# A four-layer graph network on one core: a bias moved to GpSimd, squares summed on VectorE, and new orders for all engines

## The chip, the cores and the metric

The kernel runs on one core of a Trainium2 chip. The metric is the device time of one execution in microseconds (us); the number given for a kernel is the median of its runs. Five engines work at the same time, each through its own list of instructions in order: TensorE (PE in the profile; PEld is its weight load), VectorE (DVE), ScalarE (ACT), GpSimd (POOL) and SyncE (SP, here only the issuer of DMAs). They wait for each other through semaphores.

## The reference

128 graphs of 64 nodes with 256 features pass through four layers; after each, x = layernorm(x + layer(x)) over the features.

```python
# layer 0: attention with 8 heads of 64
attn = softmax(q k^T * scale) * 0.33 + 0.33 * adj + 0.33 * exp(-adj)   # with the node mask
x = layernorm(x + (attn v) W_out + b_out)
# layer 1
x = layernorm(x + relu(concat(x, (adj x) / max(deg, 1e-6)) W^T))
# layer 2: two hypergraph convolutions, conv(h, W, b) = Dn * (H (Be * (H^T (h W^T)))) + b, H = (adj != 0)
h = layer_norm(relu(conv(x, W1, b1)), gamma, beta)      # over 512 hidden features
x = layernorm(x + conv(h, W2, b2) + x)
# layer 3
xg = x * sigmoid(deg * Wd + bd); QK = sigmoid(xg Wqk^T + bqk)
s = (QK QK^T / 16) * adj;  a = s / (sum(s) + 1e-6)
x = layernorm(x + relu((a xg) Wl^T + bl + xg Wr^T))
```

The second bias is b2 in layer 2. The sums of squares are those of the 512 hidden features, for the variance of layer_norm. The hidden features after relu are the relu rows.

## The kernel before, in words

The 128 graphs are cut into 16 groups of 8 graphs: 4 tiles of 128 rows, two graphs to a tile. Four streams work on four groups at once: N (load x transposed, split it, q and k), A (attention, layer 0), B (layers 1 and 2) and D (layer 3). In round r, N works on group r, A on r-1, B on r-2, D on r-3. There are 19 rounds, r = 0 to 18; rounds 3 to 15 have all four streams (the last 12 of these are a loop on each engine).

Within a round each engine walks a list written out by hand, `PE_ORDER`, `ACT_ORDER`, `DVE_ORDER`, `POOL_ORDER`: triples of stream, step and index. A step of one name has its part on several engines: `up` on TensorE is the product, `up` on ScalarE the relu out of the bank. The lists alone set what stands behind what; semaphores count finished parts.

TensorE writes into eight banks of PSUM. Which bank a step fills is worked out from `PE_ORDER`: streams N and A take banks 0 to 3 in turn, B and D banks 4 to 7. `filled` is the wait for a bank to be written, `emptied` the wait for what the bank held before to be read.

Large products are made of three matmuls (`product`, L1028 to L1030): each operand is split into a high part that TensorE multiplies in one pass and a low part, the difference; high x high, high x low and low x high are added. The high part is a copy on ScalarE (names `_hi`), the low part a subtraction on VectorE or GpSimd (`_lo`). Products of one step are 6 matmuls of 512 columns (k, q, v, y1, qk, y3, up), 12 of 258 columns (down) or 24 of 256 (out0). Other steps are plain fp32 matmuls or transposes.

The steps that the change touches, in stream B:

- `hid_hi` (ScalarE, L640) and `hid_lo` (VectorE, L924) split the relu rows r, four 128x512 chunks, for `down`. `hid_lo` is `tensor_tensor(r - hT_hi)`. `sq` (ScalarE, L645) squares a chunk in place, `sqsum` (GpSimd, L497) adds chunks 1 to 3 to chunk 0.
- `stat` (TensorE, L1253): four matmuls of the summed squares with a column of ones give the sum over features as one column per tile; VectorE turns it into `msq` (L930). GpSimd's four `mean_h` (L504 to L511) make 1/deviation per tile from it, and VectorE's `evict` (L936) scales the products of `down` with it into yw.
- `hyper` (TensorE): `both` (L1141), one bf16 matmul of three parts of b2 against rows of ones, then two fp32 matmuls on top (L1263). VectorE's `hyper` (L952) adds twice x2, the output of layer 1. The parts of b2 are made in the opening by VectorE (`bias_parts`, L723 to L728), and `identb` and `ones3` at its very start (L689, L690).
- `spread` (TensorE, L1206) reads x2 and is the last reader of it before `hyper`. `agg3` on GpSimd is `inv_root` (L474, L477) of layer 3; `soft` on GpSimd (L536, L541) scales the attention rows and adds adjacency terms, after which `turnp` (L1111) transposes them; ScalarE's `turnp` copies them out for `pv` (L1133), which fills two banks at once. `shift` takes the row maximum (VectorE, L828) and subtracts it (L830), and its ScalarE part is the exponential (L602). `split_low` (GpSimd, L529) makes the low part of x transposed, for k and q of the next round's A group. `mask` on GpSimd (L465) adds b_out to x (128x1024). `mean_h` on ScalarE (L650) squares the mean column of `down`.

## Time and profile before

| | |
|---|---|
| time, median of 3 runs | 1182.01 us (1181.52 to 1182.07) |
| profiled execution | 1182.41 us, span 1180.6 us, mean granted clock 0.987 |
| TensorE busy | 1120.3 us (95%) |
| weight loads busy | 943.5 us (80%) |
| VectorE busy | 918.0 us (78%) |
| ScalarE busy | 597.3 us (51%) |
| GpSimd busy | 572.8 us (49%) |
| DMA | 37.38 MB, mean 32 GB/s |

Busy time is the sum over instructions of one engine without overlaps counted twice. TensorE's matmuls are pipelined: a matmul shown with 0.28 us starts 0.12 us after the one before it, so a step is measured from start to start. "[0.37 <-DVE oT_lo L716]" behind an instruction means that the engine was idle for 0.37 us before it, ended by VectorE's instruction of line 716 that wrote oT_lo. In groups, "x12" says that so many instructions of one line are merged.

### The profile page before, as it was taken

The page shows a single profiled execution, that of the slowest core. Times are in us where ns is not written, and L with a number is a line of the kernel's source. Part 1 is how long each engine was busy: PE and PEld are TensorE (multiplying, and loading weights), DVE is VectorE, ACT ScalarE, POOL GpSimd, SP SyncE. Part 2 cuts the span into 40 slices and gives each one's busy share as a digit, 9 for nine tenths or more (in the row PEclk, how much of TensorE's full clock was granted, in tenths as well). Part 3 has the DMA queues.
Part 4 walks back from the last instruction along what each step waited for, and adds up shares of the span by engine and source line. Part 5 has one row for each costly group of instructions (what it writes and reads, how often), then busy time and mean ns, then how long its engine had stood idle before and what let it go on. Part 6 is the DMA issues. An engine that isn't in the chain of part 4 may idle for free.

```text
span 1180.6 us, 29009 instructions
## 1 busy us (share of the span) xinstructions
PE 1120.3 (95%) x10320; PEld 943.5 (80%) x10320; DVE 918.0 (78%) x2223; ACT 597.3 (51%) x1266; POOL 572.8 (49%) x732
## 2 busy tenths in 40 slices
...
DMA packets 53327, 37.38 MB, mean 32 GB/s; under 512 B 28381, under 2 KB 48166, under 8 KB 53286
## 3 DMA queue, kind: packets, MB, share of 16 engines
...
q14 instruction: 15, 0.12, 0.0%
...
## 4 chain that ended last, share of the span: by engine, by line
PE 67%; POOL 10%; issue 9%; DVE 8%; ACT 5%; DMA 0%; POOLq 0%; SPq 0%; DVEq 0%; ACTq 0%
PE bank L1028 16%; PE bank L1030 15%; PE bank L1029 15%; POOL r L497 5%; PE bank L1133 3%; PE bank L1168 2%; PE bank L1225 2%; ACT v L597 2%; PE bank L1111 2%; PE bank L1263 2%; DVE oT_lo L716 2%; POOL prob L541 2%; PE bank L1289 1%; PE bank L1098 1%; POOL prob L536 1%
## 5 line engine op out<-in xcount | busy, mean ns | idle before, releaser
L536 POOL TENSOR_TENSOR prob<-prob,srec 128x512 f32<-128x512 f32 x64 | 71.6, 1118 | 143.9 <-DVE srec L838 143.9
L474 POOL TENSOR_SCALAR var<-mv 128x2 f32<-128x2 f32 x128 | 29.0, 227 | 209.1 <-DVE mv L786 209.1
L793 DVE TENSOR_SCALAR x<-x,mv,rstd 128x256 f32<-128x256 f32 x256 | 119.2, 522 | 3.8 <-POOL rstd L477 3.3
L597 ACT ACTIVATE v<-bank 64x256 f32<-64x256 f32 x256 | 96.6, 377 | 17.7 <-PE bank L1030 15.4
L484 POOL TENSOR_TENSOR bhT<-hT,be 128x512 f32<-128x512 f32 x16 | 18.3, 1144 | 168.3 <-PE bank L1177 168.3
L782 DVE BATCH_NORM_STATS2 stats<-x 128x6 f32<-128x256 f32 x256 | 96.4, 418 | 4.4
L477 POOL TENSOR_TENSOR rstd<-var,negh 128x2 f32<-128x2 f32 x128 | 91.2, 712 | 10.7
L541 POOL TENSOR_TENSOR prob<-prob,mix 128x512 f32<-128x512 f32 x64 | 86.8, 1356 | 6.0 <-POOL prob L536 1.9
L924 DVE TENSOR_TENSOR hT_lo<-r,hT_hi 128x512 fp32r<-128x512 f32 x64 | 69.8, 1091 | 22.4 <-ACT hT_hi L640 22.2
L1028 PE MATMUL bank<-wo_hi,oT_hi 128*128 128x256 f32 x256 | 74.6, 291 | 8.9 <-DVE oT_lo L716 8.9
L1028 PE MATMUL bank<-w_hi,hT_hi 128*128 128x258 f32 x256 | 75.8, 296 | 2.7 <-DVE hT_lo L924 2.1
L585 ACT ACTIVATE qT<-bank 128x512 f32<-128x512 f32 x64 | 38.4, 600 | 78.9 <-PE bank L1030 78.9
L585 ACT ACTIVATE kT<-bank 128x512 f32<-128x512 f32 x64 | 38.2, 598 | 78.9 <-PE bank L1030 78.9
L497 POOL TENSOR_TENSOR r<-r 128x512 f32<-128x512 f32 x48 | 67.1, 1398 | 21.4 <-ACT r L645 18.4
L585 ACT ACTIVATE yl<-bank 128x256 f32<-128x256 f32 x64 | 24.7, 386 | 103.0 <-PE bank L1030 102.7
L1030 PE MATMUL bank<-wo_hi,oT_lo 128*128 128x256 f32 x256 | 73.1, 285 | 0.0
L1029 PE MATMUL bank<-wo_lo,oT_hi 128*128 128x256 f32 x256 | 73.0, 285 | 0.0
L1029 PE MATMUL bank<-w_lo,hT_hi 128*128 128x258 f32 x256 | 72.4, 283 | 0.0
L1030 PE MATMUL bank<-w_hi,hT_lo 128*128 128x258 f32 x256 | 72.1, 282 | 0.0
L1028 PE MATMUL bank<-xT_hi,wk_hi 128*128 128x512 f32 x128 | 56.6, 443 | 14.3 <-DVE wk_lo L696 13.5
L585 ACT ACTIVATE pT<-bank 128x512 f32<-128x512 f32 x64 | 34.8, 595 | 60.8 <-PE bank L1111 60.8
L845 DVE TENSOR_TENSOR x<-bank,xin 128x512 f32<-128x512 f32 x32 | 22.1, 691 | 50.8 <-PE bank L1030 50.8
...
## 6 DMA issues: line engine op xcount, KB each, us to landing
...
```

The costliest lines, as they stand in the source:

```text
L477: pool.tensor_tensor(rstd[layer][:, lo:hi], var[layer][:, lo:hi], negh[:, lo:hi], ALU.pow).then_inc(SEM[f"rstd{n}"], 1)
L497: pool.tensor_tensor(r[:, 0, :], r[:, 0, :], r[:, i, :], ALU.add).then_inc(SEM["sqsum"], 1)
L536: pool.tensor_tensor(rows_of(u), rows_of(u), srec[:, k, :].rearrange("p (h a) -> p h a", a=1) .broadcast_to([P, 2 * HP, N]), ALU.mult).the ...
L541: pool.tensor_tensor(u, u, mix[:, t:t + 2, :].rearrange("p t (a n) -> p t a n", a=1) .broadcast_to([P, 2, HP, N]), ALU.add).then_inc(SEM[" ...
L585: act.activation(dst, src[:, part], func, **kw).then_inc(SEM[ready], 1)
L597: ins = act.activation(v[e * N:(e + 1) * N, i, gr, :, :], src[gr * N:(gr + 1) * N, e], ACT.Copy)
L782: dve.bn_stats(stats[layer][:, t, :], src[:, t, :]).then_inc(SEM[f"stats{n}"], 1)
L793: ins = dve.tensor_scalar(x[:, t, :], x[:, t, :], mv[layer][:, t, 0:1], rstd[layer][:, t:t + 1], ALU.subtract, ALU.mult)
L924: dve.tensor_tensor(hT[1][:, i, :], r[:, i, :], hT[0][:, i, :].bitcast(F32), ALU.subtract).then_inc(SEM["hT_lo"], 1)
L1028: pe.matmul(out_ap, l[0], rr[0], start=(fresh and j == 0), stop=False, skip_group_check=not fresh)
L1029: pe.matmul(out_ap, l[0], rr[1], start=False, stop=False, skip_group_check=not fresh)
L1030: ins = pe.matmul(out_ap, l[1], rr[0], start=False, stop=(last and j == len(pairs) - 1), skip_group_check=not fresh)
```

## The change

The bias b2 leaves TensorE. Half of it is kept in `b2h`, broadcast over all partitions, and GpSimd adds it to x2 in place in a new step `plus_b2`, after `spread` has read x2; `hyper` on VectorE doubles x2 as before, so that the whole bias is in, and waits for the new semaphore. `both`, `ones3`, `identb`, `bias_parts`, one DMA and one memset go. `stat` on TensorE transposes the summed squares, and VectorE adds them up along the row and scales the sum. `hid_lo` becomes a `scalar_tensor_tensor` with a factor of 1. All four orders are new, and the banks stand in a table instead of being dealt out; the counts of `filled` and `emptied` are made from it for each round. ("B", "pv", 3) at the head of the new TensorE list issues nothing: it only says that this bank counts as filled one round later in the table. The first turn1 of the first group waits for six split weights.

```diff
 PE_ORDER = [
-    ("A", "k", 1), ("B", "turn1", 0), ("B", "turn1", 1), ("A", "k", 2), ("D", "turn3", 0), ("D", "turn3", 1),
-    ("A", "mixmat", 0), ("B", "y1", 0), ("D", "qk", 0), ("B", "y1", 1), ("B", "graph_b", 0), ("B", "y1", 2),
-    ("B", "agg", 0), ("B", "y1", 3), ("D", "qk", 1), ("B", "graph_c", 0), ("B", "agg", 1), ("A", "k", 3),
-    ("D", "y3", 0), ("A", "score", 0), ("D", "sim", 0), ("A", "v", 0), ("D", "y3", 1), ("D", "y3", 2),
-    ("D", "agg3", 0), ("D", "y3", 3), ("D", "agg3", 1), ("B", "graph_d", 0), ("A", "v", 1), ("D", "agg3", 2),
-    ("D", "agg3", 3), ("B", "spread", 0), ("B", "spread", 1), ("A", "v", 2), ("B", "up", 0), ("B", "up", 1),
-    ("B", "up", 2), ("B", "up", 3), ("A", "score", 1), ("A", "v", 3), ("B", "down", 0), ("B", "down", 1),
-    ("B", "stat", 0), ("A", "turnp", 0), ("A", "turnp", 1), ("B", "down", 2), ("A", "pv", 0), ("B", "down", 3),
-    ("A", "out0", 0), ("A", "pv", 1), ("A", "turnp", 2), ("A", "turnp", 3), ("B", "hyper", 0), ("A", "pv", 2),
-    ("B", "hyper", 1), ("N", "k", 0), ("A", "pv", 3), ("N", "q", 0), ("A", "out0", 1), ("N", "q", 1), ("N", "q", 2),
+    ("B", "pv", 3), ("B", "turn1", 0), ("A", "k", 1), ("B", "turn1", 1), ("D", "turn3", 0), ("A", "k", 2),
+    ("D", "turn3", 1), ("B", "y1", 0), ("D", "qk", 0), ("B", "y1", 1), ("A", "mixmat", 0), ("B", "graph_b", 0),
+    ("B", "y1", 2), ("B", "agg", 0), ("B", "y1", 3), ("D", "qk", 1), ("B", "graph_c", 0), ("A", "k", 3),
+    ("B", "agg", 1), ("D", "y3", 0), ("B", "graph_d", 0), ("A", "score", 0), ("D", "sim", 0), ("A", "v", 0),
+    ("D", "y3", 1), ("A", "v", 1), ("D", "agg3", 0), ("D", "y3", 2), ("D", "agg3", 1), ("D", "y3", 3),
+    ("B", "spread", 0), ("B", "spread", 1), ("D", "agg3", 2), ("A", "v", 2), ("D", "agg3", 3), ("B", "up", 0),
+    ("B", "up", 1), ("B", "up", 2), ("B", "up", 3), ("A", "score", 1), ("A", "v", 3), ("A", "turnp", 0),
+    ("B", "down", 0), ("A", "turnp", 1), ("B", "down", 1), ("A", "pv", 0), ("B", "stat", 0), ("B", "down", 2),
+    ("B", "down", 3), ("A", "out0", 0), ("A", "turnp", 2), ("A", "turnp", 3), ("A", "pv", 1), ("B", "hyper", 0),
+    ("A", "pv", 2), ("B", "hyper", 1), ("N", "k", 0), ("A", "out0", 1), ("N", "q", 0), ("N", "q", 1), ("N", "q", 2),
     ("N", "q", 3),
 ]
 ACT_ORDER = [
-    ("A", "mixmat", 0), ("A", "k", 1), ("B", "turn1", 0), ("B", "turn1", 1), ("D", "turn3", 0), ("D", "turn3", 1),
-    ("B", "graph_a", 0), ("B", "y1", 0), ("D", "qk", 0), ("A", "k", 2), ("B", "y1", 1), ("B", "y1", 2),
-    ("B", "y1", 3), ("D", "qk", 1), ("A", "k", 3), ("D", "y3", 0), ("D", "y3", 1), ("A", "shift", 0), ("D", "y3", 2),
-    ("A", "v", 0), ("D", "y3", 3), ("B", "graph_d", 0), ("A", "shift", 1), ("A", "v", 1), ("B", "spread", 0),
-    ("B", "spread", 1), ("A", "v", 2), ("B", "up", 0), ("B", "hid_hi", 0), ("B", "up", 1), ("B", "hid_hi", 1),
-    ("B", "up", 2), ("B", "sq", 0), ("B", "hid_hi", 2), ("B", "up", 3), ("B", "sq", 1), ("B", "hid_hi", 3),
-    ("B", "sq", 2), ("B", "sq", 3), ("B", "mean_h", 0), ("A", "shift", 2), ("B", "mean_h", 1), ("A", "shift", 3),
-    ("A", "turnp", 0), ("A", "turnp", 1), ("A", "v", 3), ("A", "pv", 0), ("A", "pv", 1), ("B", "mean_h", 2),
-    ("B", "mean_h", 3), ("N", "split", 0), ("A", "turnp", 2), ("A", "turnp", 3), ("A", "pv", 2), ("A", "pv", 3),
-    ("N", "k", 0), ("N", "q", 0), ("N", "q", 1), ("B", "hyper", 0), ("N", "q", 2), ("B", "hyper", 1), ("N", "q", 3),
+    ("B", "turn1", 0), ("A", "k", 1), ("B", "turn1", 1), ("D", "turn3", 0), ("A", "k", 2), ("D", "turn3", 1),
+    ("A", "mixmat", 0), ("B", "graph_a", 0), ("B", "y1", 0), ("D", "qk", 0), ("B", "y1", 1), ("B", "y1", 2),
+    ("B", "y1", 3), ("A", "k", 3), ("D", "qk", 1), ("D", "y3", 0), ("B", "graph_d", 0), ("A", "v", 0),
+    ("A", "shift", 0), ("D", "y3", 1), ("A", "v", 1), ("D", "y3", 2), ("D", "y3", 3), ("A", "shift", 1),
+    ("B", "spread", 0), ("B", "spread", 1), ("A", "v", 2), ("B", "up", 0), ("B", "hid_hi", 0), ("B", "up", 1),
+    ("B", "hid_hi", 1), ("B", "up", 2), ("B", "sq", 0), ("B", "hid_hi", 2), ("B", "sq", 1), ("B", "up", 3),
+    ("B", "hid_hi", 3), ("B", "sq", 2), ("B", "sq", 3), ("A", "shift", 2), ("B", "mean_h", 0), ("A", "shift", 3),
+    ("A", "turnp", 0), ("A", "turnp", 1), ("A", "v", 3), ("A", "pv", 0), ("B", "mean_h", 1), ("A", "pv", 1),
+    ("B", "mean_h", 2), ("N", "split", 0), ("B", "mean_h", 3), ("A", "turnp", 2), ("A", "turnp", 3), ("A", "pv", 2),
+    ("A", "pv", 3), ("B", "hyper", 0), ("N", "q", 0), ("N", "k", 0), ("B", "hyper", 1), ("N", "q", 1), ("N", "q", 2),
+    ("N", "q", 3),
 ]
 DVE_ORDER = [
-    ("A", "mask", 0), ("B", "turn1", 0), ("B", "turn1", 1), ("D", "turn3", 0), ("D", "turn3", 1), ("B", "graph_a", 0),
+    ("B", "turn1", 0), ("B", "turn1", 1), ("D", "turn3", 0), ("A", "mask", 0), ("D", "turn3", 1), ("B", "graph_a", 0),
     ("D", "qk", 0), ("A", "mixmat", 0), ("B", "graph_b", 0), ("B", "agg", 0), ("B", "graph_c", 0), ("D", "qk", 1),
-    ("B", "agg", 1), ("D", "y3", 0), ("A", "shift", 0), ("A", "shift", 1), ("D", "sim", 0), ("B", "scale1", 0),
-    ("D", "y3", 1), ("A", "soft", 0), ("D", "y3", 2), ("D", "agg3", 0), ("D", "y3", 3), ("D", "agg3", 1),
-    ("D", "agg3", 2), ("B", "spread", 0), ("B", "spread", 1), ("D", "agg3", 3), ("A", "soft", 1), ("B", "hid_lo", 0),
-    ("B", "hid_lo", 1), ("B", "hid_lo", 2), ("B", "hid_lo", 3), ("A", "shift", 2), ("A", "shift", 3),
-    ("B", "stat", 0), ("D", "scale3", 0), ("A", "soft", 2), ("B", "evict", 0), ("A", "soft", 3), ("A", "pv", 0),
-    ("A", "pv", 1), ("B", "evict", 1), ("A", "norm0", 0), ("B", "evict", 2), ("B", "evict", 3), ("B", "hyper", 0),
-    ("A", "pv", 2), ("A", "pv", 3), ("B", "hyper", 1), ("A", "scale0", 0), ("A", "norm0", 1), ("B", "gated", 0),
+    ("B", "agg", 1), ("D", "y3", 0), ("A", "shift", 0), ("D", "sim", 0), ("B", "scale1", 0), ("A", "shift", 1),
+    ("D", "y3", 1), ("A", "soft", 0), ("D", "agg3", 0), ("D", "y3", 2), ("D", "agg3", 1), ("D", "y3", 3),
+    ("B", "spread", 0), ("B", "spread", 1), ("D", "agg3", 2), ("D", "agg3", 3), ("A", "soft", 1), ("B", "hid_lo", 0),
+    ("B", "hid_lo", 1), ("B", "hid_lo", 2), ("A", "shift", 2), ("B", "hid_lo", 3), ("A", "shift", 3),
+    ("A", "soft", 2), ("A", "soft", 3), ("A", "pv", 0), ("B", "stat", 0), ("A", "pv", 1), ("D", "scale3", 0),
+    ("B", "evict", 0), ("B", "evict", 1), ("B", "evict", 2), ("B", "evict", 3), ("A", "norm0", 0), ("A", "pv", 2),
+    ("A", "pv", 3), ("B", "hyper", 0), ("B", "hyper", 1), ("A", "norm0", 1), ("A", "scale0", 0), ("B", "gated", 0),
     ("A", "scale0", 1), ("B", "gated", 1),
 ]
 POOL_ORDER = [
-    ("B", "graph_b", 0), ("B", "agg", 0), ("B", "agg", 1), ("A", "mask", 0), ("A", "soft", 0), ("D", "agg3", 1),
-    ("A", "soft", 1), ("B", "sqsum", 1), ("B", "sqsum", 2), ("B", "sqsum", 3), ("D", "agg3", 3), ("B", "mean_h", 0),
-    ("B", "mean_h", 1), ("A", "soft", 2), ("A", "soft", 3), ("B", "mean_h", 2), ("B", "mean_h", 3),
-    ("N", "split_low", 0), ("A", "norm0", 0), ("B", "gate", 0), ("B", "hyper", 0), ("B", "hyper", 1),
-    ("A", "norm0", 1),
+    ("B", "graph_b", 0), ("B", "agg", 0), ("A", "mask", 0), ("B", "agg", 1), ("A", "soft", 0), ("B", "plus_b2", 0),
+    ("D", "agg3", 1), ("D", "agg3", 3), ("A", "soft", 1), ("B", "sqsum", 1), ("B", "sqsum", 2), ("B", "sqsum", 3),
+    ("A", "soft", 2), ("A", "soft", 3), ("B", "mean_h", 0), ("B", "mean_h", 1), ("B", "mean_h", 2),
+    ("B", "mean_h", 3), ("N", "split_low", 0), ("B", "gate", 0), ("A", "norm0", 0), ("B", "hyper", 0),
+    ("B", "hyper", 1), ("A", "norm0", 1),
 ]
```

```diff
+BANKS = {
+    "k": (1, 5, 2, 1), "turn1": (6, 3), "turn3": (4, 7), "mixmat": (0,), "y1": (5, 4, 1, 2), "qk": (2, 4),
+    "cnt": (7,), "agg": (4, 3), "sym": (6,), "y3": (7, 5, 0, 6), "s_even": (4, 2), "s_odd": (2, 0), "sim": (0,),
+    "v": (3, 1, 5, 6), "agg3": (4, 2, 4, 2), "gT": (6,), "spread": (3, 0), "up": (3, 6, 5, 7), "down": (3, 2, 0, 7),
+    "stat": (7,), "pT": (5, 1, 3, 6), "oT": (1, 4, 6, 5), "out0": (1, 4), "hyper": (2, 3), "q": (6, 0, 2, 3),
+}
...
+            def plus_b2(g, i):
+
+                if isinstance(g, int) and g == 0:
+                    pool.wait_ge(bias_in, 16 * 8)
+                    pool.tensor_scalar(b2h[:, :], b2h[:, :], 0.5, None, ALU.mult).then_inc(half_ready, 1)
+                    pool.wait_ge(half_ready, 1)
+                pool.wait_ge(*filled("spread", 1, g))
+                pool.tensor_tensor(xl[1][:, :, :], xl[1][:, :, :],
+                                   b2h[:, :].rearrange("p (a d) -> p a d", a=1).broadcast_to([P, T, D]),
+                                   ALU.add).then_inc(SEM["x2b_ready"], 1)
...
-            dve.wait_ge(early_in, 16 * 3)
-            dve.tensor_copy(identb[:, :], ident[:, :]).then_inc(setup_dve, 1)
-            dve.tensor_copy(ones3[:, :], onesf).then_inc(setup_dve, 1)
-            done[0] = 2
+            dve.wait_ge(early_in, 16 * 2)
...
-                    bias_parts(b2row[:, 0:D], 0, D)
...
-                dve.tensor_tensor(hT[1][:, i, :], r[:, i, :], hT[0][:, i, :].bitcast(F32),
-                                  ALU.subtract).then_inc(SEM["hT_lo"], 1)
+                dve.scalar_tensor_tensor(out=hT[1][:, i, :], in0=r[:, i, :], scalar=1.0, in1=hT[0][:, i, :].bitcast(F32),
+                                         op0=ALU.mult, op1=ALU.subtract).then_inc(SEM["hT_lo"], 1)
...
-                dve.tensor_scalar(msq[:, :], bank_of("stat", 0)[:, 0:T], 1.0 / HID, EPS_LN, ALU.mult,
-                                  ALU.add).then_inc(SEM["msq_ready"], 1)
+                dve.tensor_reduce(hsum[:, :], bank_of("stat", 0)[:, :].rearrange("p (t n) -> p t n", t=T), AX.X,
+                                  ALU.add).then_inc(SEM["hsum_ready"], 1)
+                dve.wait_ge(*count("hsum_ready", g, 1))
+                dve.tensor_scalar(msq[:, :], hsum[:, :], 1.0 / HID, EPS_LN, ALU.mult, ALU.add).then_inc(SEM["msq_ready"], 1)
...
-                dve.wait_ge(*count("x2_ready", g, 2))
+                dve.wait_ge(*count("x2b_ready", g, 1))
...
+                if isinstance(g, int) and g == 0 and name == "turn1" and i == 0:
+                    pe.wait_ge(weights_ready, 6)
...
-                    ins = pe.matmul(bank_of("stat", 0)[:, t:t + 1], r[:, 0, t * P:(t + 1) * P], one[:, 0:1],
-                                    start=True, stop=True)
+                    ins = pe.transpose(bank_of("stat", 0)[:, t * P:(t + 1) * P], r[:, 0, t * P:(t + 1) * P], ident[:, :])
...
-                both(dst, 0)
                 for k in range(2):
-                    ins = pe.matmul(dst[:, k * D:(k + 1) * D], gT[:, 2 * i + k, :], yw[:, 2 * i + k, :], start=False,
-                                    stop=(k == 1), skip_group_check=True)
+                    ins = pe.matmul(dst[:, k * D:(k + 1) * D], gT[:, 2 * i + k, :], yw[:, 2 * i + k, :], start=True, stop=True)
```

## Rows read from the trace of the kernel before

**Rows 1.** Busy time by stretch, core 0: stretch, length, busy us by engine, granted clock, DMA

```profile
540.00:610.00 70.00, 69.39 (x650) 58.67 (x649) 56.34 (x137) 37.26 (x80) 36.18 (x46) 1.00 0.10 30
```

**Rows 2.** Timeline of TensorE, graph_d in rounds 3 and 16: start, length, instruction

```profile
157.31 0.60 PE L1195 MATMUL bank<-ident,hT 128*128 128x128 f32 x4
...
1061.43 0.60 PE L1195 MATMUL bank<-ident,hT 128*128 128x128 f32 x4
```

**Rows 3.** Timeline of TensorE, tail of a full round

```profile
587.32 0.50 PE L1028 MATMUL bank<-wv_hi,xT_hi 128*128 128x512 f32 x1
...
588.81 0.28 PE L1028 MATMUL bank<-w_hi,hT_hi 128*128 128x258 f32 x1
...
591.59 0.28 PE L1030 MATMUL bank<-w_hi,hT_lo 128*128 128x258 f32 x1
592.04 1.02 PE L1253 MATMUL bank<-one,r 128*128 128x1 f32 x8 [0.18 <-POOL r L497]
592.93 1.07 PE L1111 MATMUL bank<-ident,prob 128*128 128x128 f32 x8
593.75 0.36 PE L1028 MATMUL bank<-w_hi,hT_hi 128*128 128x258 f32 x1
...
598.55 0.39 PE L1028 MATMUL bank<-wo_hi,oT_hi 128*128 128x256 f32 x1 [0.37 <-DVE oT_lo L716]
...
602.38 0.38 PE L1141 MATMUL bank<-bias,ones 96*128 96x512 bf16 x1
602.60 1.03 PE L1263 MATMUL bank<-yw,gT 128*128 128x256 f32 x4
...
606.03 0.49 PE L1028 MATMUL bank<-xT_hi,wk_hi 128*128 128x512 f32 x1
```

**Rows 4.** Timeline of VectorE, first half of shift 2

```profile
589.30 0.68 DVE L828 TENSOR_REDUCE smax<-bank 128x8 f32<-128x512 f32 x1
```

**Rows 5.** One line's instructions (ns min/median/max): hid_lo, and a scalar form

```profile
L924 DVE TENSOR_TENSOR hT_lo<-r,hT_hi x64: 639/1224/1377, 96.8 to 1136.6; 128x512 fp32r<-128x512 f32 x64
...
L999 DVE SCALAR_TENSOR_TENSOR x<-yr,x x32: 691/692/693, 158.7 to 1174.4; 128x512 f32<-128x512 f32 x32
```

**Rows 6.** Timeline of ScalarE, the copies of turnp 0 and 1

```profile
593.60 1.09 ACT L585 ACTIVATE pT<-bank 128x512 f32<-128x512 f32 x2 [0.91 <-PE bank L1111]
```

**Rows 7.** Timeline of all engines in the opening

```profile
19.67 0.47 DVE L801 SCALAR_TENSOR_TENSOR mi<-masks,mcst 72x256 bf16<-72x256 uint8 x1
...
19.98 2.43 POOL L465 TENSOR_TENSOR xin<-xin,bout 128x1024 f32<-128x1024 f32 x1 [8.49 <-DMA xin<-in_x]
20.07 2.63 DVE L801 SCALAR_TENSOR_TENSOR mj<-masks,mcst 72x256 bf16<-72x256 uint8 x1
```

**Rows 8.** Timeline of GpSimd, tail of a full round

```profile
587.53 4.37 POOL L497 TENSOR_TENSOR r<-r 128x512 f32<-128x512 f32 x3 [0.47 <-ACT r L645]
...
594.96 0.19 POOL L504 TENSOR_TENSOR var<-msq,mean 128x1 f32<-128x1 f32 x1
...
596.20 1.04 POOL L536 TENSOR_TENSOR prob<-prob,srec 128x512 f32<-128x512 f32 x1
...
598.57 1.04 POOL L536 TENSOR_TENSOR prob<-prob,srec 128x512 f32<-128x512 f32 x1
...
603.39 2.51 POOL L529 TENSOR_TENSOR xT_lo<-xTin,xT_hi 128x512 fp32r<-128x512 f32 x2
```

**Rows 9.** Timeline of VectorE, opening

```profile
9.94 0.41 DVE L689 CAST identb<-ident 128x128 bf16<-128x128 f32 x1 [9.94 <-DMA gT<-in_ones_c]
...
11.50 0.68 DVE L695 CAST wk_hi<-r 128x1024 fp32r<-128x1024 f32 x1
...
66.81 0.28 DVE L723 CAST bias<-bhT 1x256 bf16<-1x256 f32 x1
...
68.97 0.22 DVE L723 CAST row0p<-gT 128x64 bf16<-128x64 f32 x1
```

**Rows 10.** Timeline of TensorE, opening

```profile
71.42 0.28 PE L1046 MATMUL bank<-mj,mi 8*128 8x128 bf16 x2 [3.19 <-DVE mj L801]
```

141 lines of the change are left out of this document (61 added, 80 removed).

## The prediction

> **What bounds the kernel now.** I read the stretches of time first. In a middle stretch of 70.00 us TensorE is busy for 69.39 us at full granted clock (1.00, the 2.4 GHz level), VectorE for 56.34, GpSimd for 36.18 [rows 1]. So a full round ends when TensorE has done its list, and a microsecond is won there only by taking work or a stall off TensorE. The timeline of TensorE gives the round: graph_d starts at 157.31 and, 13 rounds later, at 1061.43, so a round is 69.55 us, and 13 rounds (r = 3 to 15) make 904 of the 1180.6 us [rows 2]. Then I walked one round step by step; a step's length is the start of the next step less its own. Two stalls stand there: stat starts 0.45 us after the last matmul of down ahead of it, where down's 24 start 0.12 apart (588.81 to 591.59, 23 steps), so 0.33 lost; out0 0 waits 0.37 for oT_lo [rows 3]. The rest of the idle time is in the rounds that open and close the program.
>
> **The change on TensorE, per full round.** (1) The bias matmul ahead of each hyper: 602.38 to 602.60, 0.22 us, two per round: -0.44. (2) stat: eight passes with a one-column operand take 592.04 to 592.93, 0.89 us. Four transposes replace them; the eight of turnp 0 and 1 take 592.93 to 593.75, 0.82, so four take 0.41: -0.48. (3) stat now stands behind turnp 0, down 1 and pv 0, and between pv 0 and out0 0 there are now stat and two downs, 3.3 us, instead of one down: I let both stalls go, -0.70; what is late next is worked out below. (4) The order breaks the long runs of split products oftener: by my count 17 blocks of other work between them instead of 13. The first matmul behind a block takes 0.36 instead of 0.28 (593.75 against 588.81), so four more cost about 0.3; what a step costs on the way into a block varies about as much, so I take +0.15. All from [rows 3]. Without any new wait: 69.55 - 0.44 - 0.48 - 0.70 + 0.15 = 68.1; a second addition, step by step over the new list, gave 67.6. I take 67.9.
>
> **The new wait.** I looked for the first place where TensorE runs ahead of the others. It is pv 0, which needs the copies of both turnp blocks out of the banks. ScalarE makes them behind the exponential of shift 3, and VectorE's new order puts hid_lo 3 between shift 2 and shift 3. From the end of score 1 (587.32 in the round shown, where v 3 begins): VectorE is free about 0.3 later (hid_lo 2, by my addition of its list), shift 2 takes twice 0.68 [rows 4] (the subtraction as long as the maximum), hid_lo 3 1.22 [rows 5], shift 3 another 1.36, the exponential as long as one of the two copies, 0.55, the copies 1.09 [rows 6], hops about 0.1: 6.0 us. TensorE reaches pv 0 after v 3 (587.32 to 588.81, 1.49), turnp 0 and 1 (0.82) and two downs of 1.45 with 0.08 behind each transpose block: 5.4 us. So it waits 0.6 to 0.7, taken as 0.7, and the round is 67.9 + 0.7 = 68.6: 0.95 less than before, 12.4 us over 13 rounds. Bounds: nothing waits (67.9), or a wait and 1.0 more somewhere else (69.6).
>
> **The scalar form of hid_lo.** As a plain subtraction it takes 0.64 us at least, 1.22 in the median, 1.38 at most. A 128x512 scalar form with two SBUF operands (L999) takes 0.69 each time [rows 5]. None of these that I found lay beside a long GpSimd instruction, so the trace bounds the new hid_lo by 0.69 and 1.22. The nearest row decides for the slow end: mj is a scalar form with two SBUF operands, and beside GpSimd's 2.43 us addition it took 2.63 us, where its twin mi just before took 0.47 [rows 7]. The new order still has soft 1 and the sums of squares on GpSimd while hid_lo runs, so I take 1.22, no gain. The Trainium skill, "SBUF — State Buffer", section "Who interferes with whom", says the same of the instruction's operands and not of its kind: with two SBUF inputs VectorE contends with a GpSimd instruction that reads SBUF. By that rule the edit is worth nothing beside GpSimd; by the rows of 0.69 alone each hid_lo would be 0.53 shorter.
>
> **GpSimd's new bias.** It is a 128x1024 addition like the one of 2.43 us [rows 7]. It waits for TensorE's spread 1 and lies in front of both inv_root steps of agg3 and of soft 1. GpSimd has 34 of 70 us free [rows 1], and soft 1 cannot start before VectorE's agg3 3 and its own sum, 3 us after the addition has ended by my addition of VectorE's list. So I cost it at nothing; uncovered it costs 2.43 per round. Next is the line that ends at k 0, which needs both split_low: from the end of score 1, hid_lo 3 is done at 2.9, the square another 0.55, sqsum 3 1.46 (a third of 4.37), soft 2 and 3 twice 2.37, four mean_h at 1.24, split_low 2.51 [rows 6, 8]: 17.2 us. TensorE reached k 0 18.71 after that point (587.32 to 606.03) and will reach it after 18.71 - 0.44 - 0.48 - 0.70 = 17.1, or 17.8 with the wait at pv 0 [rows 3]. So the line is covered by 0.6 us behind that wait, and without the wait it would be 0.1 late itself.
>
> **The other additions.** VectorE's stat gets a reduction of 128x512 from a bank, 0.68 [rows 4], and a small instruction. evict needs it, but the four mean_h stand behind soft 3 now, so it is off the path; uncovered, in the last rounds, it costs 0.7 and the shorter stat and hyper give 0.9 back: nothing. The waits on banks that I checked in the new list have 0.3 us or more each.
>
> **The opening.** VectorE starts at 9.94 when the ones have landed; casting identity and ones takes until 11.50. Both go: -1.6, or 0 if the weights land only then. The three parts of the bias take 66.81 to 68.97 on VectorE: -2.2 [rows 9]. TensorE is idle there for 3.19 us until mj [rows 10], and in the new order y1 does not stand behind mixmat, so another 1.2 of this stall can go. Sum -5, bounds -2 and -8 (another bank for oT frees TensorE from an earlier wait too).
>
> **The sum.** 12.4 (full rounds) + 5 (opening) + 1.8 (the removed TensorE work, 0.92, in rounds 2 and 16) = 19.2. Against the profiled execution (1182.41 us with its 1180.6 span) this gives 1163.2; that execution is 0.4 above the median shown, 1182.01, so I forecast 1163. Its own range, from a wait at pv 0 of 0.4 to 1.1 and the opening's bounds, is 1155 to 1171.
>
> **Rivals.** *A: the scalar form does escape* (0.69 for each hid_lo). For it: the even 0.69 rows; against: mj. Then shift 3 and the line to k 0 come 0.5 earlier, the wait nearly goes, the round is 67.9 to 68.0: another 0.65 x 13 = 8.5 less, 1154. The skill's rule named above speaks against this one. *B: the stalls come back elsewhere.* VectorE's low parts of spread end only about 0.8 us ahead of up 0 by my addition; if its list runs 1.7 later, TensorE waits 0.9 there and the round is back at 69.5. Only the opening and rounds 2 and 16 are won: 1182 - 6.8 = 1175. For it: VectorE is busy 80% of a round. *C: slower, through GpSimd's line.* Place: soft 1, now behind the new addition and two inv_root steps instead of one. Behind it the three sums (4.37) could end about 0.6 before the last square allows, by my addition, and k 0 has 0.6 of cover; so soft 1 may be 1.2 late free of charge, and each microsecond beyond is one per round. It eats the whole gain from 1.2 + 0.95 + 6.8/13 = 2.7 us late; at 3.2 the round is 70.6 and the time 1182 + 13.6 - 6.8 = 1189. Against it: GpSimd is half idle. *D: no change*: opening gain small and the round near 69.4: 1182 - 2 - 2 = about 1180.
>
> **Chances.** Forecast 0.57, A 0.17, B 0.13, C 0.08, D 0.05. A measurement of this kernel tells 0.2%, 2.4 us, from no change. Faster: 0.57 + 0.17 + 0.13 = 0.87; within 0.2%: 0.05; slower: 0.08. The range of 8 in 10 takes the forecast, most of A and most of B: 1152 to 1175.
>
> **What would show it.** The start-to-start time of graph_d: 68.6 for the forecast, 67.9 for A, 69.5 for B, over 70 for C. Four transposes of stat in 0.4 us; no matmul ahead of hyper. A wait of pv 0 on the copies of pT, some 0.7 per round: if it is missing, the chain through hid_lo 3 was sized wrong; if k 0 waits on split_low instead, GpSimd's line leads. hid_lo's median 1.2 (forecast) or 0.69 (A). The first y1 near 67, where before even mixmat stood at 71.42. The forecast is wrong if TensorE is no longer busy about 99% of a middle stretch.

## The result and the profile after

The changed kernel takes 1173.15 us (median of 5 runs, 1167.77 to 1175.73), the kernel before 1182.01 (1181.34 to 1182.56): ratio 0.991, 95% interval [0.9895, 0.993]. It is faster, inside the range, by 8.9 us where 19 were forecast. The profiled execution took 1173.15 us, its span 1171.4.

The same stretch as in [rows 1], of the kernel after, from the view of busy time by stretch:

```profile
540.00:610.00 70.00, 68.08 (x639) 57.48 (x639) 56.46 (x138) 37.04 (x79) 37.74 (x46) 1.00 0.09 27
```

TensorE is busy for 68.08 us of 70, not for 69.39: it has less to do and waits more. The prediction called itself wrong if the 99% went, and it did. The timeline of TensorE has graph_d of rounds 3 and 16 [rows 2] here:

```profile
141.93 0.60 PE L1198 MATMUL bank<-ident,hT 128*128 128x128 f32 x4
...
1047.70 0.60 PE L1198 MATMUL bank<-ident,hT 128*128 128x128 f32 x4
```

That is 905.8 us for 13 rounds, 69.67 each, against 69.55 before and 68.6 forecast. The loop, which was to give 12.4 us, gave nothing. To see where the 8.9 came from, I cut both timelines at the start of the last matmul of q 3 in each round:

| stretch | before | after | difference |
|---|---|---|---|
| start, to the first cut | 22.18 | 21.86 | -0.3 |
| round 1 | 42.05 | 42.20 | +0.2 |
| round 2 | 64.56 | 58.60 | -6.0 |
| 13 full rounds | 904.35 | 905.74 | +1.4 |
| the rest, to the end of the span | 147.5 | 143.0 | -4.5 |

Opening and closing gave 10.6, the loop took 1.4 back. The waits of TensorE, from the view of waits (who waits, for whom: us in total, times, longest):

```profile
PE bank L1142 <- ACT pT L600: 13.0, 15, 0.9
PE bank L1037 <- DVE hT_lo L931: 7.9, 10, 1.1
PE bank L1142 <- issue: 2.7, 12, 0.2
```

The first is pv 0 behind ScalarE's copies, the wait that was forecast. The second was not forecast: down 0 waits for hid_lo's last part. The rounds come in two kinds: eight of about 70.1 us with both waits, four of 69.15 with the first alone, and round 3 of 68.12 with neither. The tail of a round of the first kind, from the timeline of TensorE, against [rows 3]:

```profile
516.61 0.39 PE L1037 MATMUL bank<-w_hi,hT_hi 128*128 128x258 f32 x1 [0.78 <-DVE hT_lo L931]
...
520.05 1.16 PE L1142 MATMUL bank<-pT,v 64*64 64x64 f32 x64 [0.92 <-ACT pT L600]
521.14 0.66 PE L1256 MATMUL bank<-ident,r 128*128 128x128 f32 x4
521.55 0.37 PE L1037 MATMUL bank<-w_hi,hT_hi 128*128 128x258 f32 x1
...
528.51 1.03 PE L1264 MATMUL bank<-yw,gT 128*128 128x256 f32 x4
529.76 1.16 PE L1142 MATMUL bank<-pT,v 64*64 64x64 f32 x64 [0.22 <-issue]
530.85 1.13 PE L1264 MATMUL bank<-yw,gT 128*128 128x256 f32 x4
531.63 0.59 PE L1037 MATMUL bank<-xT_hi,wk_hi 128*128 128x512 f32 x1
```

stat's four transposes take 0.41 (521.14 to 521.55), as forecast. No bias matmul stands ahead of hyper, but behind the first hyper TensorE now idles 0.22, and the profile shows nothing that it waits for.

What makes the two kinds of round is one meeting of VectorE and GpSimd. The second sum of squares (GpSimd) and hid_lo 3 (VectorE) in a round of 70.1, and then in two of 69.15, from the timelines of the two engines:

```profile
514.73 1.28 POOL L512 TENSOR_TENSOR r<-r 128x512 f32<-128x512 f32 x1
514.75 1.81 DVE L931 SCALAR_TENSOR_TENSOR hT_lo<-r,hT_hi 128x512 fp32r<-128x512 f32 x1
...
655.02 1.85 POOL L512 TENSOR_TENSOR r<-r 128x512 f32<-128x512 f32 x1
655.02 0.68 DVE L931 SCALAR_TENSOR_TENSOR hT_lo<-r,hT_hi 128x512 fp32r<-128x512 f32 x1
...
724.14 1.84 POOL L512 TENSOR_TENSOR r<-r 128x512 f32<-128x512 f32 x1
724.16 0.68 DVE L931 SCALAR_TENSOR_TENSOR hT_lo<-r,hT_hi 128x512 fp32r<-128x512 f32 x1
```

In the long round hid_lo 3 takes 1.81 and the sum its 1.28; in the short ones hid_lo 3 takes 0.68 and the sum 1.85. The one that loses stands still for most of the other's time. It is a near tie, and the recorded start does not name the winner: GpSimd stands first in both kinds, by 0.016 to 0.019 us in the eight long rounds and by 0.007 to 0.014 in the four short ones. In round 3 hid_lo 3 is 0.055 ahead and takes 0.68 too. The tie also fits the spread of the runs: 1167.8 to 1175.7 is 8 us, eight rounds won or lost at 0.98 each; rounds were counted in the profiled run alone.

The Trainium skill, "SBUF — State Buffer", section "Who interferes with whom", says that issue order and not the shape of the operation decides who blocks. The first pair agrees: GpSimd, 0.02 ahead, keeps its 1.28. In the others VectorE keeps its 0.68 although GpSimd's recorded start is no later, so the record does not show who issued first there.

The opening, against [rows 7, 9, 10], timelines of GpSimd, VectorE and TensorE of the kernel after:

```profile
9.51 2.93 POOL L544 TENSOR_TENSOR xT_lo<-xTin,xT_hi 128x512 fp32r<-128x512 f32 x2 [7.07 <-ACT xT_hi L595]
10.57 0.75 DVE L707 CAST wk_hi<-r 128x1024 fp32r<-128x1024 f32 x1 [10.57 <-DMA ident<-in_ident_c]
11.36 2.17 DVE L708 TENSOR_TENSOR wk_lo<-r,wk_hi 128x1024 fp32r<-128x1024 f32 x1
13.62 0.77 PE L1037 MATMUL bank<-xT_hi,wk_hi 128*128 128x512 f32 x1 [13.62 <-DVE wk_lo L708]
...
67.95 0.39 PE L1037 MATMUL bank<-wm_hi,hT_hi 128*128 128x512 f32 x1
...
70.84 0.28 PE L1055 MATMUL bank<-mj,mi 8*128 8x128 bf16 x2
```

VectorE casts the weights 0.9 us earlier, but wk_lo now lies beside GpSimd's 2.93 us and takes 2.17, so the first matmul starts where it did (13.54 before). The first y1 is at 67.95 (forecast: near 67), and the 3.19 us stall ahead of mixmat is gone.

With the stall went a stretch of lower clock behind it. In the kernel before, after TensorE had been idle for these 3.19 us, the granted clock was 0.50, the 1.2 GHz level, and the matmuls of y1 start 0.43 apart; from 75.83 on they start 0.23 apart. Its busy time by stretch and its timeline of TensorE:

```profile
72.30:75.70 3.40, 3.40 (x9) 2.62 (x9) 2.92 (x11) 1.45 (x4) 0.00 (x0) 0.50 0.02 5
```

```profile
72.50 0.63 PE L1029 MATMUL bank<-wm_lo,hT_hi 128*128 128x512 f32 x1
72.93 0.63 PE L1030 MATMUL bank<-wm_hi,hT_lo 128*128 128x512 f32 x1
...
75.83 0.40 PE L1028 MATMUL bank<-wm_hi,hT_hi 128*128 128x512 f32 x1
76.07 0.40 PE L1029 MATMUL bank<-wm_lo,hT_hi 128*128 128x512 f32 x1
```

Nine of these matmuls take 3.72 us (72.11 to 75.83) where 0.23 each would be 2.1, so the lower clock cost about 1.6, an estimate from these rows. Over the whole of round 2 the granted clock is 0.97 in the kernel before and 1.00 in the changed one.

### The profile page after: what moved, and what is told of

Read it like the earlier page. It is cut to its first block, busy times and chain, and to the rows that moved or that the text cites. A ratio compares the mean times of both kernels' runs of the same rounds, so it can differ in the third digit from the quotient of the medians.

```text
span 1171.4 us, 29058 instructions
## 1 busy us (share of the span) xinstructions
PE 1106.3 (94%) x10224; PEld 931.3 (80%) x10224; DVE 924.3 (79%) x2231; ACT 595.3 (51%) x1266; POOL 611.8 (52%) x748
## 4 chain that ended last, share of the span: by engine, by line
PE 61%; DVE 23%; issue 10%; ACT 3%; POOL 1%; DMA 1%; DVEq 0%; ACTq 0%; SPq 0%; POOLq 0%
PE bank L1037 16%; PE bank L1039 15%; PE bank L1038 15%; DVE hT_lo L931 4%; PE bank L1142 3%; DVE smax L835 3%; PE bank L1171 3%; PE bank L1264 2%; DVE x L1008 2%; DVE x L800 2%; PE bank L1228 1%; DVE stats L789 1%; ACT pT L600 1%; PE bank L1120 1%; DVE yr L990 1%
## 5 line engine op out<-in xcount | busy, mean ns | idle before, releaser
L551 POOL TENSOR_TENSOR prob<-prob,srec 128x512 f32<-128x512 f32 x64 | 68.2, 1066 | 92.7 <-DVE srec L845 91.8
L800 DVE TENSOR_SCALAR x<-x,mv,rstd 128x256 f32<-128x256 f32 x256 | 88.0, 405 | 3.3 <-POOL rstd L481 2.8
L1037 PE MATMUL bank<-w_hi,hT_hi 128*128 128x258 f32 x256 | 79.1, 309 | 7.9 <-DVE hT_lo L931 7.9
L931 DVE SCALAR_TENSOR_TENSOR hT_lo<-r,hT_hi 128x512 fp32r<-128x512 f32 x64 | 78.8, 1264 | 5.2 <-ACT hT_hi L655 5.2
L512 POOL TENSOR_TENSOR r<-r 128x512 f32<-128x512 f32 x48 | 72.2, 1504 | 14.8 <-ACT r L660 12.5
L728 DVE TENSOR_TENSOR oT_lo<-bank,oT_hi 128x512 fp32r<-128x512 f32 x64 | 42.4, 685 | 42.4 <-ACT oT_hi L623 42.1
L1039 PE MATMUL bank<-w_hi,hT_lo 128*128 128x258 f32 x256 | 72.3, 282 | 0.0
L728 DVE TENSOR_TENSOR hT_lo<-bank,hT_hi 128x512 fp32r<-128x512 f32 x64 | 42.9, 690 | 32.5 <-ACT hT_hi L600 32.4
```

The costliest lines, as they stand in the source:

```text
L512: pool.tensor_tensor(r[:, 0, :], r[:, 0, :], r[:, i, :], ALU.add).then_inc(SEM["sqsum"], 1)
L728: dve.tensor_tensor(lo, src, hi.bitcast(F32), ALU.subtract).then_inc(SEM[f"{name}_lo"], 1)
L800: ins = dve.tensor_scalar(x[:, t, :], x[:, t, :], mv[layer][:, t, 0:1], rstd[layer][:, t:t + 1], ALU.subtract, ALU.mult)
L931: dve.scalar_tensor_tensor(out=hT[1][:, i, :], in0=r[:, i, :], scalar=1.0, in1=hT[0][:, i, :].bitcast(F32), op0=ALU.mult, op1=ALU.subtract ...
L1037: pe.matmul(out_ap, l[0], rr[0], start=(fresh and j == 0), stop=False, skip_group_check=not fresh)
L1039: ins = pe.matmul(out_ap, l[1], rr[0], start=False, stop=(last and j == len(pairs) - 1), skip_group_check=not fresh)
```

## Experiments

My theory: the edits do take work off TensorE, but the new orders open waits that eat it (down 0 by the meeting above, pv 0 by ScalarE's copies), and GpSimd's line to k 0 is nearly as long as TensorE's, so that work saved ahead of k 0 is not saved time. Rival: the edited operations are worth nothing, or cost. Each ratio below is to the kernel before as measured beside that run (its medians lie between 1181.5 and 1183.5), with the 95% interval.

**The orders without the edits.** From the kernel after, the three operations put back:

```diff
-  pe.transpose(bank_of("stat", 0)[:, t * P:(t + 1) * P], r[:, 0, t * P:(t + 1) * P], ident[:, :])
+  pe.matmul(bank_of("stat", 0)[:, t:t + 1], r[:, 0, t * P:(t + 1) * P], one[:, 0:1], ...)
+  both(dst, 0)                          # bias ahead of each hyper
-  dve.scalar_tensor_tensor(out=hT[1]...  # hid_lo
+  dve.tensor_tensor(hT[1]...
```

> The changed kernel's orders, banks and bookkeeping with the three old operations: bias matmul ahead of each hyper, stat as eight one-column passes, hid_lo as a plain subtraction. Theory (the operations save TensorE 0.9 us a round, and the new orders open two waits that eat it): TensorE gets its 0.44 + 0.48 us a round back, so rounds of about 71.0 where down 0 waits for hT_lo and 70.0 where only pv 0 waits; over 13 rounds some +12 us on the changed kernel, and the three parts of the bias return to the opening (+2): about 1187. Rival (the orders carry the gain, the operations none): 1173, rounds as in the changed kernel.

Measured: 1174.62 us, 0.9934 [0.9915, 0.9953]. The theory said 1187, the rival 1173: the rival's number came. Nearly the whole gain belongs to the orders. Its waits, from the view of waits:

```profile
PE bank L1142 <- ACT pT L594: 12.1, 15, 0.9
PE bank L1037 <- DVE hT_lo L933: 4.4, 6, 1.1
```

The same two waits, and the same two kinds of round: 69.2 and 70.3, against 69.15 and 70.1 with the edits (four of the 13 are long in this profiled run, eight in the changed kernel's, so only rounds of one kind are compared). As long as these waits stand, the three edits are worth 0.1 to 0.2 us a round, not 0.92. The plain hid_lo has the same durations as the scalar form, 0.68 in the short rounds and 1.81 in the long ones: the form makes no difference. Against the kernel before, the orders alone give 2.1 in round 2 and 3.6 behind the last cut.

**The edits without the orders.** In the kernel before, with its own orders, the bias on GpSimd alone, stat alone, and both:

```diff
-    ("A", "soft", 0), ("D", "agg3", 1),
+    ("A", "soft", 0), ("B", "plus_b2", 0), ("D", "agg3", 1),     # and both() and the bias parts go
...
-    pe.matmul(bank_of("stat", 0)[:, t:t + 1], ...)               # stat by transposes
+    pe.transpose(bank_of("stat", 0)[:, t * P:(t + 1) * P], ...)
```

> The kernel before with its own orders; only the second bias moves to GpSimd (its addition stands behind soft 0), the bias matmuls and the three parts of the bias go. Theory: TensorE's work sets the round, so -0.44 x 15 = -6.6 and about -2.2 to -3 in the opening: 1172 to 1173, rounds of 69.1. Rival (GpSimd's line to k 0, whose split_low ended 0.13 us ahead of k 0 in the kernel before, is the second bound): what TensorE saves behind score 1 is waited for at k 0, and a 2.4 us addition ahead of it makes it worse: rounds of 69.5 or more, 1179 or slower.

> The kernel before with its own orders; only stat changes: four transposes instead of eight one-column passes, and VectorE adds them up (0.68 us) ahead of the mean square. Theory (GpSimd's line to k 0 as second bound): the mean square comes 0.3 to 0.7 later, so mean_h and split_low on GpSimd do too, TensorE waits at k 0, and the saved 0.48 is lost with some more: rounds of 69.6 to 69.9, 1182 to 1187. Rival (TensorE alone sets the round): 69.07, about -7: 1175.

> The kernel before with its own orders and both edits that take work off TensorE (second bias on GpSimd, stat by transposes). Theory (GpSimd's line to k 0): TensorE arrives 0.9 us earlier at k 0 and waits there for split_low, rounds of 69.6 to 70, and only the opening is won: 1179 to 1184. Rival (TensorE alone): rounds of 68.6, 1182 - 12 - 2.5 = about 1167, which is below the changed kernel: then the new orders only cost.

Measured: bias 1180.15 us, 0.998 [0.9968, 0.9991], rounds of 69.8; stat 1184.57, 1.0013 [1.0002, 1.0024], rounds of 69.86; both 1185.36, 1.0028 [1.0018, 1.0038], rounds of 70.18. With 0.92 us less work on TensorE the round is 0.6 longer. The waits at k 0, which the view of the kernel before does not list, one line from each of the three views of waits:

```profile
PE bank L1025 <- POOL xT_lo L534: 5.3, 12, 0.5
```

```profile
PE bank L1031 <- POOL xT_lo L530: 5.8, 12, 0.5
```

```profile
PE bank L1028 <- POOL xT_lo L535: 7.8, 14, 0.6
PE bank L1111 <- POOL prob L547: 4.0, 12, 0.4
```

This is GpSimd's line. In the kernel before split_low ended 0.13 ahead of k 0 ([rows 3, 8]: 603.39 + 2.51 = 605.90 against 606.03). I took that for a small margin, and it is none: the same 0.13 lies between the two where k 0 plainly waits, as in the timelines of GpSimd and TensorE of the run of both edits (602.58 + 2.51 = 605.09 against 605.22):

```profile
602.58 2.51 POOL L535 TENSOR_TENSOR xT_lo<-xTin,xT_hi 128x512 fp32r<-128x512 f32 x2
605.22 0.49 PE L1028 MATMUL bank<-xT_hi,wk_hi 128*128 128x512 f32 x1 [0.58 <-POOL xT_lo L535]
```

So k 0 stood behind GpSimd's line in the kernel before already. For the bias alone this line was the rival in what I expected, and the rival's numbers came; for stat alone the theory's came. Both edits together came out worse than the theory: 70.18 and 1185.4 for its 69.6 to 70 and 1179 to 1184. The bias alone gains its 4.0 us in round 2 and gives 2.2 back over the 13 rounds.

**That line made shorter.** The same kernel of both edits, and GpSimd makes mean_h for two tiles at once (i is 1 and 3 only, and the maximum and the power go alike):

```diff
-    pool.tensor_tensor(var[4][:, i:i + 1], msq[:, i:i + 1], mean2[:, i:i + 1], ALU.subtract)
+    pool.tensor_tensor(var[4][:, i - 1:i + 1], msq[:, i - 1:i + 1], mean2[:, i - 1:i + 1], ALU.subtract)
```

> The kernel before with its own orders, the second bias on GpSimd and stat by transposes (as in the run of both edits), and GpSimd makes mean_h for two tiles at once: its line to k 0 is some 2 us shorter. Theory (that line kept both edits from paying): k 0 no longer waits, rounds of 69.0 to 69.3 instead of 70.18, 1168 to 1173. Rival (the edits cost on VectorE's or TensorE's side): rounds of 70, 1183 or slower.

Measured: 1166.45 us, 0.9877 [0.9861, 0.9894]; rounds of 68.74, 1.44 below the run without it; the wait of k 0 on xT_lo is gone from the view. That is a little better than the theory's 69.0 to 69.3. So it was GpSimd's line that kept both edits from paying: with it out of the way the kernel before with both edits, in its own orders, takes 15 us less. The pairs of mean_h without the two edits were not run. Busy time of that kernel in the middle stretch:

```profile
540.00:610.00 70.00, 69.25 (x649) 58.74 (x647) 56.57 (x139) 37.36 (x80) 37.13 (x40) 1.00 0.09 28
```

**The meeting of hid_lo 3 and the second sum.** From the kernel after, first with the sums cut to one column:

```diff
-    pool.tensor_tensor(r[:, 0, :], r[:, 0, :], r[:, i, :], ALU.add)
+    pool.tensor_tensor(r[:, 0, 0:1], r[:, 0, 0:1], r[:, i, 0:1], ALU.add)
```

> The changed kernel with GpSimd's three sums of squares cut to one column each (that part of the sums is left out), so that no GpSimd instruction reads SBUF while hid_lo 3 runs. Theory (who starts first of hid_lo 3 and the second sum decides between the two kinds of round): hid_lo 3 takes 0.68 in every round, the wait of down 0 on hT_lo is gone in all of them, the wait of pv 0 on ScalarE's copies stays near 0.8, and k 0 finds split_low done: all rounds alike at about 69.0, 1162 to 1164. Rival (the wait of down 0 comes from ScalarE's or VectorE's list and not from the sums): two kinds of round stay, 70.1 among them, about 1170.

Measured: 1164.11 us, 0.9835 [0.9804, 0.9866]; rounds 4 to 15 all within 0.05 of 69.0 (round 3 at 68.1). hid_lo 3 takes 0.68 in all 13. The line of all four hid_lo in this kernel (ns, min/median/max) and its wait at pv 0:

```profile
L931 DVE SCALAR_TENSOR_TENSOR hT_lo<-r,hT_hi x64: 639/693/2045, 90.2 to 1118.3; 128x512 fp32r<-128x512 f32 x64
```

```profile
PE bank L1142 <- ACT pT L600: 12.5, 15, 0.9
```

In the kernel after the median is 1533. One kind of round is left and the wait at pv 0 stays: as the theory has it. The runs still lie 3.9 us apart (1161.81 to 1165.72), so the tie is not the whole of a spread. Then with the whole sums, the second of them waiting for hid_lo 3:

```diff
+    if i == 2:
+        pool.wait_ge(*count("hT_lo", g, HC))
```

> The changed kernel, but GpSimd's second sum of squares waits until hid_lo 3 is written, so that hid_lo 3 always runs alone. Theory (the tie makes the slow rounds): hid_lo 3 takes 0.68 in every round, the second sum ends where it ended in the rounds of 69.1, down 0 never waits: all 13 rounds at 69.1 to 69.2, the time 13 - 5 = 8 rounds x 0.98 below the profiled run of the changed kernel, 1163 to 1166, and runs close together. Rival (the later second sum makes GpSimd's line to k 0 late): k 0 waits more, rounds of 69.5 and over, 1169 or slower.

Measured: 1172.22 us (1170.55 to 1173.08), 0.9928 [0.9911, 0.9944]; rounds 4 to 15 at 69.5 to 69.6. hid_lo 3 takes 0.68 in all 13 rounds, and the wait of down 0 is gone from the loop. The round is 0.4 longer than the theory's 69.1: GpSimd loses that time, and from pv 0 to k 1 of the next round it is 22.55 us instead of 22.17. The meeting is shown to make the two kinds of round; that a later second sum costs at k 0 was the rival's point, and the time is the rival's.

**Moving hid_lo 3 and the copies.** In the kernel after, VectorE's hid_lo 3 ahead of shift 2; then ScalarE's copies of turnp ahead of shift 3 as well; then mean_h by pairs on top:

```diff
-    ("A", "shift", 2), ("B", "hid_lo", 3), ("A", "shift", 3),                      # VectorE
+    ("B", "hid_lo", 3), ("A", "shift", 2), ("A", "shift", 3),
...
-    ("A", "shift", 3), ("A", "turnp", 0), ("A", "turnp", 1),                       # ScalarE
+    ("A", "turnp", 0), ("A", "turnp", 1), ("A", "shift", 3),
```

> The changed kernel with VectorE's hid_lo 3 ahead of shift 2 instead of behind it. Theory: hid_lo 3 leaves the place where it meets GpSimd's second sum, down 0's wait goes, and the wait of pv 0 stays near 0.8, as shift 3 ends where it ended: rounds of 69.1, about 1164. Rival (the collision only moves on to another pair of instructions, and shift 3 ends later): pv 0 waits 1.6 or more, rounds of 70 and over, 1173 or slower.

> As the one with hid_lo 3 ahead of shift 2, and ScalarE copies both blocks of turnp ahead of shift 3's exponential. Theory (GpSimd's line to k 0 is the next bound): the wait of pv 0 goes too, TensorE reaches k 0 some 0.8 earlier and waits there for split_low: rounds of 69.0, no better than with the one move, about 1163. Rival (GpSimd's line moves forward with hid_lo 3): rounds of 68.2, about 1152.

> Both moves of before, and GpSimd makes mean_h for two tiles at once (two times some 1.5 us instead of four times 1.24). Theory: split_low ends 2 us earlier, and none of the three waits is left: rounds of 68.1 to 68.3, 13 x 1.5 = 19 us below the changed kernel's mix of rounds: 1152 to 1155. Rival (the next wait is another one, as evict now comes in pairs and VectorE's list is 80% full): rounds of 69 and over, 1163 or slower.

Measured: 1180.74 us, 0.9977 [0.9963, 0.999], rounds of 70.07; 1172.20, 0.9906 [0.9879, 0.9934], rounds of 69.5; 1165.75, 0.9852 [0.9824, 0.988], rounds of 69.1. The first move is worse than nothing: hid_lo 3 only meets the first sum instead of the second, and everything behind it is later. From the timeline of both engines and from the view of waits of that kernel:

```profile
584.58 1.73 POOL L512 TENSOR_TENSOR r<-r 128x512 f32<-128x512 f32 x1
585.41 1.46 DVE L931 SCALAR_TENSOR_TENSOR hT_lo<-r,hT_hi 128x512 fp32r<-128x512 f32 x1 [0.24 <-ACT hT_hi L655]
```

```profile
PE bank L1142 <- ACT pT L600: 25.9, 17, 1.7
```

pv 0 waits 1.7 in each round: the rival. With the copies moved, 0.43 is left of it, and the pairs of mean_h give 0.41 at k 0 (22.69 to 22.28 from pv 0 to k 1 of the next round). With the copies moved, neither the theory's round came nor the rival's (69.5 against 69.0 and 68.2); with the pairs the rival's came, another wait. What was left shows in the timeline of TensorE of the third, at down 3:

```profile
587.41 0.39 PE L1037 MATMUL bank<-w_hi,hT_hi 128*128 128x258 f32 x1 [0.24 <-DVE hsum L937]
```

stat and down 3 share bank 7, and down 3 stands behind VectorE's reduction. I had not seen this in the new bank table.

**All four at their places.** On the kernel after: the second sum waits for hid_lo 3, mean_h by pairs, and

```diff
-    ("B", "sq", 3), ("A", "shift", 2), ("B", "mean_h", 0), ("A", "shift", 3), ("A", "turnp", 0), ("A", "turnp", 1),
+    ("A", "shift", 2), ("B", "sq", 3), ("B", "mean_h", 0), ("A", "turnp", 0), ("A", "turnp", 1), ("A", "shift", 3),
...
-    "stat": (7,)
+    "stat": (5,)
```

> Four moves on the changed kernel: the second sum waits for hid_lo 3; ScalarE makes shift 2's exponential ahead of the last square and copies both blocks of turnp ahead of shift 3's exponential; mean_h for two tiles at once; stat in a bank of its own (5 instead of 7, which down 3 takes next). Theory: down 0, pv 0, k 0 and down 3 no longer wait, rounds of 68.1 to 68.4, 1152 to 1156. Rival (VectorE's list, 81% full in a round of 69, gives the next wait): rounds of 68.8 and over, 1161 or slower.

Measured: 1150.93 us (1150.39 to 1151.29), 0.9744 [0.9728, 0.976]: faster than both kernels. Rounds of 67.91, a little below the theory's 68.1. Its middle stretch, and graph_d of rounds 4 and 16:

```profile
540.00:610.00 70.00, 69.75 (x653) 59.27 (x649) 58.07 (x142) 38.06 (x83) 37.10 (x41) 1.00 0.09 28
```

```profile
210.13 0.60 PE L1200 MATMUL bank<-ident,hT 128*128 128x128 f32 x4
...
1025.25 0.60 PE L1200 MATMUL bank<-ident,hT 128*128 128x128 f32 x4
```

TensorE is busy again for 99.6% of the stretch; 815.1 us for 12 rounds. Its chain of waits, by engine:

```profile
PE 92%; DVE 3%; ACT 2%; issue 1%; POOL 1%; DMA 1%; SPq 0%; POOLq 0%; DVEq 0%
```

In the kernel after TensorE holds 61% of that chain and VectorE 23%. The four moves were run together, so what each gives beside the others is not shown.

**What the edits are worth then.** The same four moves with the three old operations:

> The same four moves as in the run of 1150.9 us, but with the three old operations (bias matmuls ahead of each hyper, stat as eight one-column passes, hid_lo as a plain subtraction). It tells what the edited operations are worth once TensorE waits for nothing. Theory (part of the saving returns as TensorE's own idle time: behind the first hyper it waits 0.22 for its sequencer where the bias matmul stood, and the products of down behind the four transposes start later): rounds 0.4 to 0.6 longer than 67.9, so 68.3 to 68.5, and with the three parts of the bias back in the opening (+2 to +4) 1158 to 1164. Rival 1 (as forecast, the whole 0.92 is won): rounds of 68.8, 1165 to 1168. Rival 2 (the operations are worth nothing in the loop): rounds of 67.9, 1153 to 1155.

Measured: 1160.01 us, 0.9797 [0.9776, 0.9818], rounds of 68.37: 0.46 a round more than with the edits, within the theory's 0.4 to 0.6. Of the 9.5 us between the two profiled runs, 5.1 lie in the 13 rounds (888.7 against 883.6), 2.3 in round 2, where the parts of the bias are back, and 2.4 behind the last cut. The last need not be the operations': the granted clock there is 0.90 with the old ones and 0.93 with the new. By the two ratios the kernels are 6.3 us apart. The part from the first hyper to k 0, in the timeline of TensorE of the four moves with the edits:

```profile
585.51 1.03 PE L1266 MATMUL bank<-yw,gT 128*128 128x256 f32 x4
586.76 1.16 PE L1144 MATMUL bank<-pT,v 64*64 64x64 f32 x64 [0.22 <-issue]
587.85 1.13 PE L1266 MATMUL bank<-yw,gT 128*128 128x256 f32 x4
588.63 0.58 PE L1039 MATMUL bank<-xT_hi,wk_hi 128*128 128x512 f32 x1
```

Without the bias matmuls the two hypers take 2.03 (1.25 and 0.78), with them 1.72 and the matmuls 0.45: 0.14 saved of 0.45. stat gives 0.91 less 0.41, 0.50, as forecast. That is 0.64; the last 0.18 goes to other steps that take longer with the edits (24 matmuls of q 5.37 for 5.23, the two out0 0.1 together), and I can't name the cause. Why TensorE idles 0.22 behind hyper without the bias matmul stays open: "issue" only says that no other engine is seen to hold it.

The run with the old operations also shows what k 0 cost in the kernel before, as the operations are the same and split_low ends 1.76 us ahead of k 0. hyper 1 and the step behind k 0, in the timeline of TensorE of the kernel before and then of this run:

```profile
604.93 1.03 PE L1263 MATMUL bank<-yw,gT 128*128 128x256 f32 x4
...
607.51 0.40 PE L1028 MATMUL bank<-xT_hi,wq_hi 128*128 128x512 f32 x1
```

```profile
592.54 1.03 PE L1276 MATMUL bank<-yw,gT 128*128 128x256 f32 x4
...
594.79 0.28 PE L1039 MATMUL bank<-wo_hi,oT_hi 128*128 128x256 f32 x1
```

That is 2.58 against 2.25: k 0 stood 0.33 late in the kernel before. Its busy time does not show it, as hyper 1 counts as busy until 605.96 and k 0 starts at 606.03.

## Why the prediction was right and wrong

The sign and the range came out, the sum did not: the loop's 12.4 us are missing, and opening and closing gave 10.6 where 6.8 stood. Of my cases, B describes the loop best (round back at 69.5, measured 69.67; 1175, measured 1173), though the wait that it named, at up 0, is not where the time went. I gave it 0.13. That the time lies in the range is partly luck: opening and closing gave 3.8 more than I had, for reasons that I had only in part, and the range reached to 1175 for case B.

- **The step that failed: "I let both stalls go ... what is late next is worked out below".** Below, I worked out one wait and stopped. That one is right in place and cause: pv 0, on the copies behind shift 3, 0.8 to 0.9 for the 0.7 forecast. The size is partly luck: in a round of 69.15 hid_lo 3 took 0.68 for the 1.22 of my sum, but hid_lo 2 ended 0.85 behind score 1 for my 0.3, and pv 0 started 0.5 behind the copies for my 0.1. And the same list has hid_lo 3 on the way to down 0, which TensorE reaches earlier than pv 0, and I never put the two times side by side. Where hid_lo 3 takes 1.81, in 8 of 13 rounds, down 0 waits 0.78.
- **The price of hid_lo.** "1.22, no gain" was right in its reason (it meets GpSimd, the form does not matter) and wrong as one number: it is 0.68 or 1.81 by who wins a near tie. A median hides two values, and the end of a chain runs on the large one.
- **TensorE's saved work, -0.92.** It was counted right instruction by instruction, -0.44 and -0.48 or so. It is worth 0.46 where nothing waits, 0.1 to 0.2 in the changed kernel, and less than nothing (+0.6) in the orders of before. With the pairs of mean_h those orders gave 0.8 (69.55 to 68.74), of which 0.33 is the wait at k 0 that went; the 0.5 left agrees with 0.46.
- **"Two stalls stand there."** There was a third, the 0.33 at k 0. I took the 18.71 us to k 0 for TensorE's own time and 99% busy for no wait.
- **GpSimd's line.** I named it, sized it 17.2 us from the end of score 1 to split_low and gave it 0.6 us of cover; in the rounds of 69.15 it took 17.95, there was no cover, and k 0 came 0.2 late. The page of before had a sign that I passed over, its chain of waits by engine:

```profile
PE 67%; POOL 10%; issue 9%; DVE 8%; ACT 5%; DMA 0%; POOLq 0%; SPq 0%; DVEq 0%; ACTq 0%
```

GpSimd holds 10% of it. With the line that tight, TensorE was not the only bound, and my first paragraph ("won there only by taking work or a stall off TensorE") needed the second half: and by keeping GpSimd's line shorter.
- **"The waits on banks that I checked in the new list have 0.3 us or more each."** Down 3 behind stat in bank 7 has none to spare.
- **The orders.** I priced them at -0.70 for two stalls and +0.15 for the broken runs. With the old operations and no waits the round is 68.37 against 69.55, so the orders, with the four moves, held 1.2. The two stalls and the 0.33 at k 0 make 1.03 of it.
- **The opening.** The start gave 0.3 and not 1.6: near the lower bound that I had stated, but for another reason (wk_lo beside GpSimd). The bias parts and y1's place gave more: -6.0 in round 2 for about -4.3 (2.2, 1.2 and 0.92). The 1.6 of lower clock behind the stall, which I did not count, fits the difference. The bias alone gave 4.0 there, with the stall at 1.03 instead of 3.19 and a granted clock of 1.00; the orders alone gave 2.1, with 0.97.
- **The closing.** I had only 0.9 of removed work for it; it gave 4.5, of which the orders alone give 3.6. Why is not shown; I take it that the work of a next round no longer fills the gaps there, so that the order counts for more. I did not walk those rounds.
- **Rival A** (the scalar form escapes) is out: plain and scalar form have the same durations. **C** did not happen in the new orders; in the old ones its price came by its place, GpSimd's line, and both edits together were slower. In **D** my sum is wrong, 1182 - 2 - 2 is 1178 and not 1180; nothing hangs on it.
